# Products of ones on TensorE inside the waits of the recurrent layer, the linear attention and the 16-head attention

## Chip, core and metric

The kernel runs on one core of one Trainium2 chip, as one launch. The metric is the device time of that launch in microseconds; the time before is the median of three runs, 1260.48 us (1258.39 to 1263.32).

## What is computed

Twelve residual sublayers on an activation of 2 x 512 x 256 floats, in this order: FFN, recurrent layer, FFN; mixture, linear attention, mixture; mixture, 16-head attention, mixture; ternary FFN, 16-head attention with wide heads, ternary FFN. Every sublayer works on the layer norm of the running sum. The three that the change touches are these:

```python
# recurrent layer (x + ...)
xr, y = jnp.split(jnp.einsum('bsh,rh->bsr', x, W_xy), 2, axis=-1)
xc = _causal_conv1d(xr, conv_w, conv_b)
h = _rg_lru_scan(xc, _block_diag_linear(xc, ig_w, ig_b), _block_diag_linear(xc, ag_w, ag_b), a_param)
out = jnp.einsum('bsr,hr->bsh', jax.nn.gelu(y, approximate=False) * h, W_resid)
...
# linear attention (x + ...)
Q, K, V = jnp.split(_layernorm(X, ln_w, ln_b) @ W_in + b_in, 3, axis=-1)
A = jnp.sum(_cos_sim(_rope_half(K)) * V, axis=-2)
Y = (A[:, None, :] * _rope_half(Q)) @ W_out + b_out + X
...
# 16-head attention (x + ...), heads of 16
scores = jnp.where(causal, -jnp.inf, jnp.einsum('bhqd,bhkd->bhqk', q, k) * scale)
ctx = jnp.einsum('bhqk,bhkd->bhqd', jax.nn.softmax(scores, axis=-1), v)
out = ctx @ Wo.T + bo
```

## The kernel before

The 512 tokens of each of the two batch elements stand as four tiles of 128. A unit is one sublayer for one batch element, 24 in all; each engine has its own program, which goes through the units in order, written out by hand, and semaphores tie the programs together. No scheduler moves anything: the order on an engine is the order of the code. A float32 product is made of three products of fp32r halves (`mm3`, lines 282 to 284: high by high, low by high, high by low), so every operand is first split into a high half by ScalarE and a low half by VectorE.

The recurrent layer (units 2 and 3, `pe_rglru`, `act_rglru`, `dve_rglru`) handles both batch elements together. TensorE projects, then makes the gates' products; ScalarE makes eight sigmoids (`rg_sigm`), then decay and roots; VectorE makes the gate input (`rg_n`), `rg_m2`, the scan's input (`rg_in`), the scan (`rg_scan`) and the gated halves (`rg_glo`). Then TensorE's `out(0)` and `out(1)` make 24 products of 256 columns each into `acc`, banks 6 and 7, and VectorE adds them to the sum (line 459, `x_res0`, `x_res1`). `out(1)` also waits for the residual of the first batch element. `pe_T` (line 415) then transposes the normalised rows of the next unit, an FFN, in eight transposes of 128 x 128; ScalarE and VectorE split them, and the FFN's first products follow.

The linear attention (units 8 and 9, `pe_lin1`) makes K and V in 24 products of 512 columns, waits until VectorE has read them (`l_kv`), makes q in 18, sums over the tokens with a column of ones (line 1649, waits for `l_prod`), transposes for the next unit, and makes the output in 24 products of 256 columns once VectorE has split q times the sums (`l_qlo`).

The 16-head attention (units 14 and 15, `pe_att2`) makes q, k and v, then goes head by head: scores of head h + 1 (line 1768, four products, tile `a_sk` and `a_sq`, filled by six copies on SP's queue for most heads), products of head h - 1 with v, transposes of head h's normalised exponentials (line 1818, ten). VectorE takes the minimum (line 1779), ScalarE the exponential, GpSimd normalises (line 1805), and the transposes go to SBUF through ScalarE (line 1834) and VectorE (line 1842). At head 0 there is no earlier head, so between the scores of head 1 and the transposes of head 0 TensorE has nothing to do.

Of the kernel before, what the change touches and what calls it, by code (L numbers as in the profile page):

```python
# [33 lines left out]
P = 128  # L34
# [3 lines left out]
TT = T // P  # L38
# [73 lines left out]
def build(nc, a, out, stop=N_UNITS):  # L112

    with ExitStack() as ctx:
# [61 lines left out]
        def f32(ap):  # L176
            return ap.bitcast(F32)
# [253 lines left out]
        def dve_T(v, u):  # L431
            if u >= stop:
                return
            b = u % 2
            for c in range(DC):
                v.wait_ge(sem("ln_hi"), 2 * u + c + 1)
                src = ps[:, T_bank(u) + c, :]
                if KIND[u] == LIN1:
                    v.tensor_scalar(lin_tmp[:, c, :], src, lin_cols[:, c:c + 1], lin_cols[:, 2 + c:3 + c],
                                    ALU.mult, ALU.add).then_inc(sem("l_tmp"), 1)  # L440
                    v.wait_ge(sem("l_tmp"), DC * b + c + 1)
                    src = lin_tmp[:, c, :]
                v.tensor_tensor(xl[:, b, c, :], src, f32(xh[:, b, c, :]), ALU.subtract).then_inc(sem("ln_lo"), 1)

        def pe_ready(pe, u):

# [852 lines left out]
        def pe_rglru(pe, u):  # L1299
# [35 lines left out]
            gates(1, 0)  # L1335
            gates(1, 1)
            pe.wait_ge(sem("rg_sigm"), 8)
            out(0)
            out(1)
            pe_T(pe, u + 2)  # L1340

        def act_rglru(s, u):
# [290 lines left out]
        def pe_lin1(pe, u):  # L1633
            b = u % 2
            pe.wait_ge(sem("w_split"), RAW0["lin1"] + 4)
            pe_ready(pe, u)
            for t in range(TT):
                mm3c(pe, ps[:, 2 + t, :], [xTt(b, c, t) for c in range(DC)], [rc(c * 2 * D, 2 * D) for c in range(DC)])\
                    .then_inc(sem("l_kvmm"), 1)
            for k in range(3):  # L1640
                if k == 0:
                    pe.wait_ge(sem("l_kv"), TT * b + 3)
                mm3c(pe, ps[:, 2 + k, :], [rc(L_Q + (c * 3 + k) * P, P) for c in range(DC)],
                     [xT(b, c) for c in range(DC)]).then_inc(sem("l_qmm"), 1)
            units_done(pe, u)
            pe.wait_ge(sem("l_prod"), TT * (b + 1))
            for c in range(DC):
                for t in range(TT):
                    last = pe.matmul(ps[:, 6, c:c + 1], lin_xn[:, b, t, c * P:(c + 1) * P], ones[:, 0:1],
                                     start=(t == 0), stop=(t == TT - 1))  # L1650
            last.then_inc(sem("l_sum"), 1)
            pe_T(pe, u + 1)
            pe.wait_ge(sem("l_qlo"), DC * (b + 1))
            for t in range(TT):
                last = mm3c(pe, acc(t), [(lin_qh[:, c, t * P:(t + 1) * P], lin_ql[:, c, t * P:(t + 1) * P])
                                         for c in range(DC)], [rc(L_WO + c * D, D) for c in range(DC)])
                if t % 2:
                    last.then_inc(sem("l_out"), 1)
# [202 lines left out]
        def pe_att2(pe, u):  # L1861
# [18 lines left out]
            def scores(h):  # L1880
                if h == 1:
                    pe.wait_ge(sem("a2_second"), 16 * 6 * (b + 1))
                else:
                    pe.wait_ge(sem(f"a2_stack{h % 2}"), 16 * 6 * ((n0 + h) // 2 + 1 - (h % 2) * (b + 1)))
                pe_scores(pe, n0 + h,
                          lambda i: a2_sq[0:3 * HD2, h % 2, i * P:(i + 1) * P], lambda n: a2_sk[0:3 * HD2, h % 2, 0:n])

            scores(0)

            def context(h):  # L1890
# [5 lines left out]
            for h in range(H):  # L1896
                f = f0 + 4 + 3 * h
                if h + 1 < H:
                    scores(h + 1)
                if h > 0:  # L1900
                    context(h - 1)
                pe_transpose_p(pe, n0 + h, h % 2, a2_p, [0, 1, 2], [f - 2, f - 1, f] if h else [f0 + 4, f0 + 2, f0 + 3])
            context(H - 1)
            pe.wait_ge(sem("at_flo"), f0 + 4 + 3 * H)
# [925 lines left out]
```

## Time and profile before

| what | us |
|---|---|
| median of three runs | 1260.48 |
| lowest, highest | 1258.39, 1263.32 |
| the profiled execution's own time | 1263.04 |
| its span, first to last instruction | 1261.2 |
| TensorE (PE) busy in it | 1091.8 (87%) |
| VectorE (DVE) busy | 849.2 (67%) |
| ScalarE (ACT) busy | 609.0 (48%) |
| GpSimd (POOL) busy | 558.2 (44%) |
| mean granted clock of TensorE | 0.940 of full |

How to read the views quoted below. Times are in us from the span's start. A row of the timeline is: start, duration, engine, line, operation, output<-inputs, shape, count, and in brackets the idle time of that engine before it and what ended it. "Issue" means that it waited for nothing the profile shows. A row of the chain is: start, duration, what; a TensorE entry of the chain lasts from the end of the previous one to its own end, so in a run of equal products it is their spacing. A row of the stretches is: stretch, its length, then busy time and count for PE, PEld (weight loads), DVE, ACT and POOL, then the granted clock of TensorE as a share of full speed (0.50 is 1.2 GHz, 1.00 is 2.4 GHz), the DMA engines' busy share and GB/s. Matmuls are pipelined, so the durations of neighbouring ones overlap.

### The profile page before, as it was taken

How to read it: one execution, taken by the hardware profiler on the slowest of the kernel's cores; microseconds unless marked ns; L12 is line 12 of the kernel's file. 1: busy time of each engine (PE TensorE's matmuls, PEld its weight loads, DVE VectorE, ACT ScalarE, POOL GpSimd, SP SyncE). 2: the span in 40 equal slices, each digit the busy share in tenths (PEclk: the TensorE clock that was granted, in tenths of full speed). 3: DMA queues.
4: the chain of work that ended last, by engine and by line, in shares of the span. 5: the costliest groups of instructions: out<-in, count | busy, mean ns of one | idle time of the engine just before them, and what ended most of it. 6: DMA issues, size and time to landing. Idle time of an engine off the chain costs nothing.

```text
span 1261.2 us, 21660 instructions
## 1 busy us (share of the span) xinstructions
PE 1091.8 (87%) x6545; PEld 936.6 (74%) x6545; DVE 849.2 (67%) x2302; ACT 609.0 (48%) x1434; POOL 558.2 (44%) x666
## 2 busy tenths in 40 slices
PE   5887478999779989988989998992899998999995
PEld 4776367778557779867767777981799997899995
DVE  4577766778977756668768876565656565665666
ACT  2455734321114345567758754550455554555552
POOL 5576618750345440254524438124344442444430
PEclk9898879999889999989989997995899998999998
DMA  5125212230013033322512123432101010010100
GB/s 171 63 66 219 87 68 83 77 113 10 1 62 120 1 114 116 115 76 66 161 34 46 24 80 101 125 112 69 44 26 50 25 50 26 26 50 25 48 2 34
DMA packets 48450, 87.85 MB, mean 70 GB/s; under 512 B 9648, under 2 KB 28464, under 8 KB 47920
## 3 DMA queue, kind: packets, MB, share of 16 engines
q1 hardware_dynamic: 41232, 70.17, 17.5%
q0 software_dynamic: 5120, 13.83, 3.6%
q10 hardware_dynamic: 2016, 2.83, 0.6%
q8 instruction: 43, 0.70, 0.2%
q14 instruction: 39, 0.32, 0.1%
HBM read 61.24 MB, written 19.27 MB: 64 GB/s over the span
## 4 chain that ended last, share of the span: by engine, by line
PE 59%; DVE 21%; ACT 9%; issue 7%; POOL 3%; DMA 1%; SPq 0%; DVEq 0%; another core or an unknown queue 0%; POOLq 0%; ACTq 0%
PE ps L282 18%; PE ps L283 16%; PE ps L284 16%; PE ps L1818 4%; DVE a_ptl L1842 3%; DVE a_p L1779 2%; ACT a_p L1787 2%; ACT a_pth L1834 1%; PE ps L415 1%; DVE x L1560 1%; PE ps L856 1%; DVE stats L326 1%; DVE ffn_hf L726 1%; PE ps L875 1%; DVE ffn_hl L730 1%
## 5 line engine op out<-in xcount | busy, mean ns | idle before, releaser
L1805 POOL TENSOR_SCALAR a_p<-a_p,small 128x128 f32<-128x128 f32 (+3 forms) x256 | 132.6, 537 | 233.5 <-DVE small L1796 233.3
L1787 ACT ACTIVATE a_p<-a_p,small 128x128 f32<-128x128 f32 (+3 forms) x256 | 141.5, 554 | 74.6 <-DVE small L1779 72.4
L1842 DVE TENSOR_TENSOR a_ptl<-ps,a_pth 128x384 fp32r<-128x384 f32 (+1 forms) x192 | 106.6, 596 | 62.7 <-ACT a_pth L1834 62.2
L282 PE MATMUL ps<-xh,wh 128*128 128x512 f32 x304 | 126.3, 416 | 10.1 <-POOL wl L507 5.8
L283 PE MATMUL ps<-xl,wh 128*128 128x512 f32 x304 | 122.8, 404 | 0.0
L284 PE MATMUL ps<-xh,wl 128*128 128x512 f32 x304 | 122.4, 403 | 0.0
L1834 ACT ACTIVATE a_pth<-ps 128x384 fp32r<-128x384 f32 (+1 forms) x192 | 90.4, 523 | 57.6 <-PE ps L1818 57.5
L1779 DVE CUSTOM_DVE_ANT_0 a_p<-ps,maskrow 128x128 f32<-128x128 f32 (+3 forms) x256 | 111.6, 483 | 5.0 <-PE ps L284 2.1
L391 POOL TENSOR_TENSOR rstd<-veps,nhalf 128x4 f32<-128x4 f32 x24 | 25.2, 1051 | 160.8 <-DVE veps L335 160.8
L476 POOL TENSOR_TENSOR wl<-raw,wh 128x1024 fp32r<-128x1024 f32 (+1 forms) x66 | 91.9, 1392 | 5.5
L1818 PE MATMUL ps<-ident,a_p 128*128 128x128 f32 x640 | 86.6, 284 | 8.3 <-POOL a_p L1805 4.2
L282 PE MATMUL ps<-m_a,xh 128*128 x240 | 84.1, 350 | 4.8 <-DVE xl L1157 1.7
L474 POOL TENSOR_SCALAR wh<-raw 128x1024 fp32r<-128x1024 f32 (+1 forms) x66 | 46.7, 708 | 82.5 <-PE ps L284 82.3
L1818 PEld LDWEIGHTS ps<-ident,a_p 128*128 128x128 f32 x640 | 73.7, 146 | 11.4 <-POOL a_p L1805 5.5
L282 PEld LDWEIGHTS ps<-xh,wh 128*128 128x128 f32 x304 | 59.0, 194 | 25.4 <-POOL wl L507 7.7
L283 PE MATMUL ps<-m_b,xh 128*128 x240 | 73.3, 305 | 0.0
L284 PE MATMUL ps<-m_a,xl 128*128 x240 | 73.2, 305 | 0.0
L1238 POOL DMA_INDIRECT raw<-moe_y,m_pos x32 | 31.6, 986 | 91.1 <-DMA moe_y<-m_y 65.6
L415 PE MATMUL ps<-ident,xn 128*128 128x128 f32 x176 | 27.8, 310 | 49.2 <-issue 31.6
L284 PEld LDWEIGHTS ps<-xh,wl 128*128 128x128 f32 x304 | 58.8, 193 | 14.5
L1560 DVE SCALAR_TENSOR_TENSOR x<-ps,small,x 128x256 f32<-128x256 f32 x128 | 61.7, 482 | 8.6 <-PE ps L284 2.2
L283 PEld LDWEIGHTS ps<-xl,wh 128*128 128x128 f32 x304 | 58.9, 194 | 10.9
(368 smaller groups left out, 3438.3 us busy)
## 6 DMA issues: line engine op xcount, KB each, us to landing
raw<-in_w SPq DMA_DIRECT2D x32, 384.0 KB
raw<-in_qk SPq DMA_DIRECT2D x16, 512.0 KB
raw<-moe_x SPq DMA_DIRECT2D x60, 128.0 KB
moe_y<-m_y SPq DMA_DIRECT2D x60, 128.0 KB
m_raw<-in_ex SPq DMA_DIRECT2D x8, 608.0 KB, 7.7
m_raw<-in_ex POOLq DMA_DIRECT2D x8, 608.0 KB, 4.2
raw<-in_v SPq DMA_DIRECT2D x16, 256.0 KB
moe_x<-drh SPq DMA_DIRECT2D x8, 480.0 KB
```

What stands on the lines that cost most here:

```text
L282: pe.matmul(o, l[0], r[0], start=start, stop=False, skip_group_check=True)
L283: pe.matmul(o, l[0], r[1], start=False, stop=False, skip_group_check=True)
L284: return pe.matmul(o, l[1], r[0], start=False, stop=stop, skip_group_check=True)
L474: g.tensor_scalar(oh, raw[:, p, at:n], 1.0, 1.0, ALU.mult, ALU.mult).then_inc(sem("w_hi"), 1)
L476: g.tensor_tensor(ol, raw[:, p, at:n], f32(oh), ALU.subtract).then_inc(sem("w_split"), 1)
L1560: v.scalar_tensor_tensor(out=xt, in0=ps[:, 2 + t, e * D:(e + 1) * D], scalar=w_moe1[:, t, 2 * k + e:2 * k + e + 1], in1=xt, op0=ALU.mult, ...
L1779: v.tensor_tensor_reduce(p[:, par, P_AT[i]:P_AT[i + 1]], ps[:, bank, at:at + KEYS[i]], maskrow[:, T - KEYS[i]:T], 1.0, -NEG, ALU.add, ALU.min,
L1787: s.activation(p[:, par, P_AT[i]:P_AT[i + 1]], p[:, par, P_AT[i]:P_AT[i + 1]], ACT.Exp, bias=h_nmx[:, par, i:i + 1], scale=scale, accum_ou ...
L1805: g.tensor_scalar(pp, pp, h_inv[:, par, i:i + 1], 1.0, ALU.mult, ALU.mult).then_inc(sem("at_norm"), 1)
L1818: last = pe.transpose(ps[:, banks[f], at:at + P], p[:, par, P_AT[i] + kb * P:P_AT[i] + (kb + 1) * P], ident[:, :])
L1834: s.activation(dst, ps[:, bank, 0:cols], func, **how).then_inc(sem("at_fhi"), 1)
L1842: ins = v.tensor_tensor(dst, ps[:, bank, 0:cols], f32(hi), ALU.subtract)
```

## The change

A helper `pe_warm` makes n products of a 128 x 128 tile of ones (bf16, `onesb`) with itself, read four times over as 512 columns, into a bank of PSUM that nobody reads before it is next written. It is called in three places, 133 products in all. In the recurrent layer 6, 6, 8, 8, 6, 8 and 6 stand ahead of `out(0)`, behind waits for the semaphores named above as these are raised; 4 and 5 stand ahead of `out(1)`, and 8 between `out(1)` and the transposes of the next unit, all into bank 2. In each unit of the linear attention 9 stand ahead of the wait for `l_kv`, 5 ahead of the sums and 6 between the transposes and the output, into bank 7; the wait for the residuals of the units before moves in front of the nine. In each unit of the 16-head attention 5 stand ahead of the scores of head 0 (bank 3) and 9 ahead of the transposes of head 0 (bank 0). The new fills are computed on operands that are constant, and nothing else is changed.

```diff
--- before.py
+++ after.py
@@ -441,6 +441,13 @@
                     v.wait_ge(sem("l_tmp"), DC * b + c + 1)
                     src = lin_tmp[:, c, :]
                 v.tensor_tensor(xl[:, b, c, :], src, f32(xh[:, b, c, :]), ALU.subtract).then_inc(sem("ln_lo"), 1)
+
+        def pe_warm(pe, n, bank):
+
+            pe.wait_ge(sem("const_ob"), 1)
+            for _ in range(n):
+                pe.matmul(ps[:, bank, :], onesb[:, :], onesb[:, :].rearrange("p (o n) -> p o n", o=1).to_broadcast([P, TT, P]),
+                          start=True, stop=True, skip_group_check=True)
 
         def pe_ready(pe, u):
 
@@ -1335,8 +1342,18 @@
             gates(1, 0)
             gates(1, 1)
             pe.wait_ge(sem("rg_sigm"), 8)
+            pe_warm(pe, 6, 2)
+            for name, count, n in (("rg_n", 3, 6), ("rg_m2", 1, 8), ("rg_m2", 2, 8), ("rg_m2", 4, 6), ("rg_in", 2, 8),
+                                   ("rg_scan", 2, 6)):
+                pe.wait_ge(sem(name), count)
+                pe_warm(pe, n, 2)
             out(0)
+            for name, count, n in (("rg_in", 4, 4), ("rg_scan", 4, 5)):
+                pe.wait_ge(sem(name), count)
+                pe_warm(pe, n, 2)
             out(1)
+            pe.wait_ge(sem("x_res0"), 8)
+            pe_warm(pe, 8, 2)
             pe_T(pe, u + 2)
 
         def act_rglru(s, u):
@@ -1639,9 +1656,12 @@
                     .then_inc(sem("l_kvmm"), 1)
             for k in range(3):
                 if k == 0:
+                    units_done(pe, u)
+                    pe_warm(pe, 9, 7)
                     pe.wait_ge(sem("l_kv"), TT * b + 3)
                 mm3c(pe, ps[:, 2 + k, :], [rc(L_Q + (c * 3 + k) * P, P) for c in range(DC)],
                      [xT(b, c) for c in range(DC)]).then_inc(sem("l_qmm"), 1)
+            pe_warm(pe, 5, 7)
             units_done(pe, u)
             pe.wait_ge(sem("l_prod"), TT * (b + 1))
             for c in range(DC):
@@ -1650,6 +1670,7 @@
                                      start=(t == 0), stop=(t == TT - 1))
             last.then_inc(sem("l_sum"), 1)
             pe_T(pe, u + 1)
+            pe_warm(pe, 6, 7)
             pe.wait_ge(sem("l_qlo"), DC * (b + 1))
             for t in range(TT):
                 last = mm3c(pe, acc(t), [(lin_qh[:, c, t * P:(t + 1) * P], lin_ql[:, c, t * P:(t + 1) * P])
@@ -1885,6 +1906,7 @@
                 pe_scores(pe, n0 + h,
                           lambda i: a2_sq[0:3 * HD2, h % 2, i * P:(i + 1) * P], lambda n: a2_sk[0:3 * HD2, h % 2, 0:n])
 
+            pe_warm(pe, 5, 3)
             scores(0)
 
             def context(h):
@@ -1899,6 +1921,8 @@
                     scores(h + 1)
                 if h > 0:
                     context(h - 1)
+                else:
+                    pe_warm(pe, 9, 0)
                 pe_transpose_p(pe, n0 + h, h % 2, a2_p, [0, 1, 2], [f - 2, f - 1, f] if h else [f0 + 4, f0 + 2, f0 + 3])
             context(H - 1)
             pe.wait_ge(sem("at_flo"), f0 + 4 + 3 * H)
```

TensorE's order at the start of the 16-head attention, first before, from the last product of v to the transposes of head 0 (`a_sk`, `a_sq`: stacked k and q; `a_p`: exponentials):

```order
L284 MATMUL ps<-rch,xl 128x256
L1768 MATMUL ps<-a_sk,a_sq 128x128 [waits a2_stack0]
...
L1768 MATMUL ps<-a_sk,a_sq 128x128 [waits at_nmx,a2_second]
...
L1768 MATMUL ps<-a_sk,a_sq 128x512 [waits at_nmx]
L1818 MATMUL ps<-ident,a_p 128x128 [waits at_flo,at_norm]
```

and the same place now:

```order
L284 MATMUL ps<-rch,xl 128x256
L449 MATMUL ps<-onesb 128x512 [waits const_ob]
L449 MATMUL ps<-onesb 128x512 x4
L1789 MATMUL ps<-a_sk,a_sq 128x128 [waits a2_stack0]
...
L1789 MATMUL ps<-a_sk,a_sq 128x128 [waits at_nmx,a2_second]
...
L1789 MATMUL ps<-a_sk,a_sq 128x512 [waits at_nmx]
L449 MATMUL ps<-onesb 128x512 [waits const_ob]
L449 MATMUL ps<-onesb 128x512 x8
L1839 MATMUL ps<-ident,a_p 128x128 [waits at_flo,at_norm]
```

Nothing is moved; five and nine products of ones stand in between, and they wait only for the ones to be written, long before (`const_ob`).

TensorE's order from the last product of `out(1)` of the recurrent layer to the first product of the next FFN, as it is now (before, the two rows of `onesb` were not there):

```order
L284 MATMUL ps<-rch,rg_cl 128x256
L449 MATMUL ps<-onesb 128x512 [waits const_ob,x_res0]
L449 MATMUL ps<-onesb 128x512 x7
L415 MATMUL ps<-ident,xn 128x128 [waits ln_lo,ln_xn,ident_in]
L415 MATMUL ps<-ident,xn 128x128 x7
L282 MATMUL ps<-xh,wh 128x512 [waits w_gu,ln_lo]
```

The eight products of ones stand ahead of the transposes, which wait for the normalised rows (`ln_xn`).

## Rows read from the trace of the kernel before

**Rows 1.** Stretches: recurrent layer's wait, and the last low stretch of the linear attention.
```profile
146.10:166.60 20.50, 5.46 (x24) 5.19 (x24) 19.16 (x24) 11.30 (x18) 5.90 (x7) 0.50 0.13 38
361.15:367.95 6.80, 3.50 (x17) 3.22 (x16) 4.90 (x7) 2.23 (x4) 2.98 (x4) 0.50 0.00 0
```

**Rows 2.** Chain: products of 512 columns (two), then of 256 columns (two).
```profile
178.04 0.43 PE ps L283
...
181.19 0.24 PE ps L283
...
342.14 0.21 PE ps L284
...
344.47 0.12 PE ps L284
```

**Rows 3.** Timeline: last sigmoid, first and last product of `out(0)`, VectorE's residual.
```profile
144.36 0.69 ACT L1368 ACTIVATE rg_ga<-ps,rgp 128x512 f32<-128x512 f32 x1 [0.75 <-remote]
160.97 0.55 PE L282 MATMUL ps<-rch,rg_ch 128*128 128x256 f32 x1 [18.78 <-issue]
166.01 0.41 PE L284 MATMUL ps<-rch,rg_cl 128*128 128x256 f32 x1
166.81 1.41 DVE L459 SCALAR_TENSOR_TENSOR x<-ps,x 128x256 f32<-128x256 f32 x4
```

**Rows 4.** Timeline: transposes inside the recurrent layer and behind it, first FFN product.
```profile
127.43 1.07 PE L415 MATMUL ps<-ident,xn 128*128 128x128 f32 x8 [3.48 <-issue]
...
173.89 1.94 PE L415 MATMUL ps<-ident,xn 128*128 128x128 f32 x8 [2.46 <-issue]
177.25 0.79 PE L282 MATMUL ps<-xh,wh 128*128 128x512 f32 x1 [1.41 <-DVE xl L443]
```

**Rows 5.** Stretch inside the recurrent layer with transposes.
```profile
124.00:130.00 6.00, 2.45 (x14) 1.88 (x14) 4.13 (x7) 4.93 (x10) 4.48 (x6) 1.00 1.01 376
```

**Rows 6.** Timeline: linear attention, first unit.
```profile
327.14 0.79 PE L282 MATMUL ps<-xh,rch 128*128 128x512 f32 x1 [3.23 <-DVE lin_kv L1705]
335.31 1.92 PE L1649 MATMUL ps<-ones,lin_xn 128*128 128x1 f32 x16 [2.23 <-DVE lin_xn L1723]
340.70 0.58 PE L282 MATMUL ps<-rch,lin_qh 128*128 128x256 f32 x1 [1.79 <-DVE lin_ql L1744]
345.14 0.40 PE L282 MATMUL ps<-rch,xh 128*128 128x512 f32 x1
345.33 0.76 DVE L459 SCALAR_TENSOR_TENSOR x<-ps,x 128x256 f32<-128x256 f32 x2 [0.83 <-PE ps L284]
```

**Rows 7.** Timeline: linear attention, second unit, and the router's first product.
```profile
360.28 1.16 PE L415 MATMUL ps<-ident,xn 128*128 128x128 f32 x8
364.73 0.58 PE L282 MATMUL ps<-rch,lin_qh 128*128 128x256 f32 x1 [3.29 <-DVE lin_ql L1744]
369.10 0.40 PE L282 MATMUL ps<-xh,rwh 128*8 128x512 f32 x1
```

**Rows 8.** Timeline: 16-head attention, first unit: scores of head 0, transposes of heads 0 to 2.
```profile
546.79 0.91 PE L1768 MATMUL ps<-a_sk,a_sq 48*128 48x128 f32 x4 [1.18 <-DMA a_sk<-a_kh]
552.18 2.39 PE L1818 MATMUL ps<-ident,a_p 128*128 128x128 f32 x10 [2.13 <-POOL a_p L1805]
559.35 1.28 PE L1818 MATMUL ps<-ident,a_p 128*128 128x128 f32 x10
563.85 1.28 PE L1818 MATMUL ps<-ident,a_p 128*128 128x128 f32 x10
```

**Rows 9.** Timeline: 16-head attention, second unit: transposes of heads 0 and 1.
```profile
650.88 2.40 PE L1818 MATMUL ps<-ident,a_p 128*128 128x128 f32 x10 [2.11 <-POOL a_p L1805]
658.19 1.28 PE L1818 MATMUL ps<-ident,a_p 128*128 128x128 f32 x10
```

**Rows 10.** Timeline: SP's issue of the last copy of a stack.
```profile
550.81 0.59 SPq L2045 DMA_DIRECT2D a_sk<-a_kh  x1
```

**Rows 11.** Chain: the landing of such a copy, in the second unit.
```profile
643.07 2.42 DMA a_sk<-a_kh
```

## The prediction

> **What bounds the kernel now.** I read the granted clock by stage first, then the order of time around every place where the clock is low and TensorE has been idle, and there who waits for TensorE when it resumes. Three stages matter. In the recurrent layer TensorE stands still for 18.78 us [rows 3] and its clock is at the lower of its two levels (0.50, that is 1.2 of 2.4 GHz) over the whole stretch of 20.50 us [rows 1]. In the linear attention it is low again after short pauses; in the last 6.80 us of it TensorE is busy for 3.50 us, all at 0.50 [rows 1]. At the start of the 16-head attention, in each of its two units, the ten transposes of head 0 take 2.39 us where those of head 1 take 1.28 us [rows 8]. What the level costs is read from neighbouring steps: a product of 512 columns follows the last after 0.43 us low and 0.24 us high, one of 256 columns after 0.21 and 0.12 us [rows 2]. So nothing the change adds can shorten a wait; what it can do is make TensorE quicker where it resumes, and that counts only where somebody then waits for TensorE.
>
> **The fills themselves.** 133 products of ones with 512 columns are added: 65 in the recurrent layer, 20 in each of the two linear-attention units, 14 in each of the two attention units. No row shows a bf16 product of 512 columns; the nearest are the fp32r ones, so I take 0.24 us at the high level and 0.43 at the low one [rows 2]. At 0.24 us each batch lies in idle time of TensorE: 48 ahead of the first output product are 11.5 us in a gap of 18.78 [rows 3]; 8 ahead of the transposes 1.9 in 2.46 [rows 4]; 9, 5 and 6 in the linear attention 2.2, 1.2 and 1.4 in 3.23, 2.23 and 1.79 [rows 6]; 5 and 9 in the attention 1.2 and 2.2 in 1.18 and 2.13 [rows 8]. I cost them at nothing; if that cover is gone, because they run at 0.43, it is the slower rival below. They wait only for semaphores that other engines raise, and the work queued behind them on TensorE waits for later ones of the same chain; no engine waits for a fill, and none issues a DMA.
>
> **Recurrent layer, inside: nothing.** The first output product (24 products of 256 columns) runs low from 160.97 and its last starts at 166.01 and takes 0.41 [rows 3]. High it would end some 2 us earlier. But its reader, VectorE's residual at 166.81, starts without a pause behind VectorE's own work [rows 3], so it can't start earlier. The second product waits for that residual. Gain 0.
>
> **Recurrent layer to the next FFN.** The eight transposes that follow take 1.94 us from 173.89, and the first FFN product starts at 177.25 [rows 4]. Eight transposes at the high level take 1.16 us [rows 7]: 0.8 less, in the chain transposes, ScalarE, VectorE, TensorE. The first seven FFN products then run at 0.43 instead of 0.24 [rows 2]: 7 x 0.19 = 1.3. Together 2.1 at most. Only the transposes stand between the fills and the FFN, with a pause on both sides, so the clock may fall once more just there; then 0.5 is left. I take 1.6.
>
> **Linear attention, first unit.** The q products and the sums of ones feed a chain in which VectorE is never idle, so they give nothing when quicker. The output product starts at 340.70 and the next work of TensorE at 345.14, 4.44 us for 24 products of which the first fifteen or so are low; high they are 24 x 0.12 = 2.9. VectorE's second half of the residual waits 0.83 us for it [rows 6]. That idle time is all that can be won: 0 to 0.8, since the pause of more than 2 us ahead of the sums [rows 6] leaves room for the clock to fall before the fills behind the transposes. I take 0.6.
>
> **Linear attention, second unit.** Here the router's products stand right behind the output product on TensorE and VectorE waits for both, so the whole 369.10 - 364.73 = 4.37 against 2.9 counts: 1.5 at most [rows 7]; 0 if the clock falls in the pause of 3.29 us ahead of it, of which six fills cover 1.4. I take 1.0.
>
> **Attention, both units.** From the transposes of head 0 to those of head 1 it is 559.35 - 552.18 = 7.17 us, from head 1 to head 2 563.85 - 559.35 = 4.50 [rows 8]; in the second unit 658.19 - 650.88 = 7.31 [rows 9]. The work per head is the same and the chain (transposes, ScalarE, VectorE, products) goes through TensorE, so at the high level up to 2.7 and 2.8 us go. Late next are the scores of head 2, whose operands come by six copies from SP's queue: the last is issued from 550.81 for 0.59 us, and such a copy lands 2.42 us behind its issue, so at 553.8, where the quick transposes would end at 552.18 + 1.2 = 553.4 [rows 8, 10, 11]: 0.4 is lost. I take 2.2 for each; the floor is -0.3, if the clock falls all the same and nine slow fills stand ahead of the transposes.
>
> **A rule against it.** The clock fell at 361.15 [rows 1] right behind the sums and eight transposes at 360.28 [rows 7]. The Trainium skill ("TensorE: Matmul & The Clock Gate", Part 4: PE-mode transpose) says that transposes do not count as busy for the clock the way products do. By that rule the FFN would start low, and so would the second linear unit's output, in spite of the fills beside the transposes. The trace speaks half against it: from 124.00 to 130.00 TensorE first stood still for 3.48 us and then made eight transposes and six products, and the clock stayed at 1.00 [rows 4, 5].
>
> **Sum.** 1.6 + 0.6 + 1.0 + 2.2 + 2.2 = 7.6 us. The profiled execution took 1263.04 us (span 1261.2 and 1.8 around it), 2.6 above the median of the three runs, 1260.48. Against its own time the sum is 1255.4; against the median, which I predict, 1252.9, so 1253. The upper ends add to 2.1 + 0.8 + 1.5 + 2.7 + 2.8 = 9.9: 1250.6.
>
> **The rivals.** (1) Transposes do not hold the clock: the 1.3 at the FFN and the 1.0 of the second linear unit go, 7.6 - 2.3 = 5.3, time 1255.2. For it: the fall at 361.15; against it: [rows 5]. (2) The fills are too few at some places: the gaps between the five fills, the two short groups of scores and the nine fills remain, and if the clock falls there in both attention units, their 4.4 shrink to some 0.5; 3.7 us are left, time 1256.8. For it: in the attention the fills just fill the gap of 1.18 us, and the scores are small products. (3) The gain is hidden anyway: the FFN is paced by GpSimd's splitting of weights and the attention by GpSimd's gathers, and what TensorE wins is waited away; then under 1 us is left, time 1260. Against it: GpSimd is released by TensorE at both places. (4) Slower: the clock does not take products of ones for work. Then each runs at 0.43 us where the clock has fallen. The 48 fills can't start before the last sigmoid ends at 144.36 + 0.69 = 145.05 and need 20.6 us, to 165.7 instead of 160.97; the output product ends at some 171.1, where VectorE wants it at 166.81: +4.3. In the attention 9 x 0.43 = 3.9 against a gap of 2.13: +1.7, twice; in the linear attention 6 x 0.43 = 2.6 against 1.79: +0.8. Sum +8.5: 1269. It decides from the point where nine fills take more than the gap, 0.24 us each. For it: no row shows such a product. Against it: wherever TensorE worked densely, whatever the operands, the level rose.
>
> **How the numbers follow.** A difference of about 0.5% (6.3 us) is what a measurement of this kernel can tell from no change. Forecast (all sums near the taken values, 1250.6 to 1256) 0.60; rival 1 0.12; rival 2 0.14; rival 3 0.07; rival 4 0.07. The forecast's own range lies across the bound of 1254.2; about five sixths of it are below. So faster by over 0.5% is 0.60 x 5/6 plus a little of rival 1, 0.52; slower 0.06; the rest, 0.42, within. The range reaches from the upper ends with half a microsecond for the run, 1250, over the forecast and rivals 1 and 2 with 1.7 us for the runs' spread, 1258.5; rivals 3 and 4 and some tails are left out.
>
> **What would show it.** In the changed profile: granted clock 1.00 over most of the recurrent layer from 150 on; the transposes of head 0 at about 1.2 to 1.3 us and head 0 to head 1 below 5.2 us in both units; the output products of the linear units at about 2.9 us; the first FFN product behind the recurrent layer followed after 0.24 us. The residual of the recurrent layer should start as before relative to VectorE's work. Fills of 0.43 us with the transposes of head 0 starting late would show rival 4; a fall of the clock between fills and head 0 rival 2; quick TensorE with the same ends of stages rival 3. The forecast is wrong if fills hold no level, or if the clock falls for reasons that the rows of one execution don't show.

## The result, and the profile after

The changed kernel took 1258.15 us (median of 20 runs, 1254.9 to 1264.31), the kernel before 1262.72 (20 runs beside them, 1257.95 to 1267.24): ratio 0.997, 95% interval 0.9957 to 0.9982. By the medians 4.6 us are won, by the ratio 3.8, between 2.3 and 5.4; the prediction had 7.6. Its profiled execution took 1257.32 us, span 1255.5, mean granted clock 0.964 (before: 1263.04, 1261.2, 0.940).

First the stretches of the changed kernel that answer to [rows 1] and to the start of the FFN. After the span of the stretch come busy time and count of PE, PEld, DVE, ACT and POOL, then the granted clock, DMA share and GB/s:

```profile
146.10:166.60 20.50, 14.14 (x72) 7.00 (x70) 20.17 (x24) 10.29 (x16) 7.34 (x7) 1.00 0.13 39
173.40:180.30 6.90, 4.70 (x24) 3.81 (x25) 1.75 (x3) 3.50 (x6) 0.39 (x1) 1.00 0.57 216
```

Products of ones do count for the clock: the recurrent layer's wait, 0.50 throughout in [rows 1], is now at 1.00. The timeline there (start, duration, engine, line, operation) answers to [rows 3] and [rows 4]:

```profile
161.04 0.39 PE L282 MATMUL ps<-rch,rg_ch 128*128 128x256 f32 x1 [1.10 <-DVE rg_cl L1482]
166.94 1.41 DVE L466 SCALAR_TENSOR_TENSOR x<-ps,x 128x256 f32<-128x256 f32 x4
171.40 1.90 PE L449 MATMUL ps<-onesb 128*128 128x512 bf16 x8
174.03 1.06 PE L415 MATMUL ps<-ident,xn 128*128 128x128 f32 x8 [0.73 <-issue]
176.67 0.50 PE L282 MATMUL ps<-xh,wh 128*128 128x512 f32 x1 [1.57 <-DVE xl L443]
```

The transposes take 1.06 us instead of 1.94. VectorE's residual (L459 before, L466 now) starts without a pause behind VectorE's own work, 0.13 us later than before. The linear attention, first and second unit, against [rows 6] and [rows 7]:

```profile
335.08 2.55 PE L449 MATMUL ps<-onesb 128*128 128x512 bf16 x6
338.62 0.58 PE L282 MATMUL ps<-rch,lin_qh 128*128 128x256 f32 x1 [0.99 <-DVE lin_ql L1765]
...
359.19 2.76 PE L449 MATMUL ps<-onesb 128*128 128x512 bf16 x6
362.73 0.39 PE L282 MATMUL ps<-rch,lin_qh 128*128 128x256 f32 x1 [0.79 <-DVE lin_ql L1765]
365.65 0.39 PE L282 MATMUL ps<-xh,rwh 128*8 128x512 f32 x1
```

In both units the clock had fallen before the six fills, which took 0.43 to 0.46 us each. In the second it was back for the output product: 365.65 - 362.73 = 2.92 us to the router instead of 4.37; in the first it was not (the product starts with 0.58 as before). The attention, first and second unit, against [rows 8] and [rows 9]:

```profile
548.43 2.12 PE L449 MATMUL ps<-onesb 128*128 128x512 bf16 x9
550.92 1.31 PE L1839 MATMUL ps<-ident,a_p 128*128 128x128 f32 x10 [0.38 <-POOL a_p L1826]
555.46 1.28 PE L1839 MATMUL ps<-ident,a_p 128*128 128x128 f32 x10
558.33 0.50 PE L282 MATMUL ps<-a_pth,drh 128*128 128x512 f32 x1 [0.76 <-DVE a_ptl L1863]
560.79 1.28 PE L1839 MATMUL ps<-ident,a_p 128*128 128x128 f32 x10
...
646.49 3.50 PE L449 MATMUL ps<-onesb 128*128 128x512 bf16 x9
649.82 1.25 PE L1839 MATMUL ps<-ident,a_p 128*128 128x128 f32 x10
654.29 1.28 PE L1839 MATMUL ps<-ident,a_p 128*128 128x128 f32 x10
```

Head 0 to head 1 takes 4.54 and 4.47 us instead of 7.17 and 7.31. In the first unit the next step gives 0.8 us back: TensorE waits 0.76 us for VectorE, and head 1 to head 2 takes 560.79 - 555.46 = 5.33 us instead of 4.50. Nearly all that the prediction wanted to see at the edited places is there. The missing part is elsewhere, and one more view of the changed kernel shows where: the attention behind head 0, second unit then first:

```profile
662.81:699.90 37.09, 34.19 (x203) 26.92 (x201) 29.66 (x112) 29.45 (x88) 15.48 (x31) 0.95 0.19 42
562.92:641.08 78.16, 69.42 (x416) 55.65 (x417) 60.86 (x202) 53.04 (x151) 36.32 (x69) 0.98 0.34 97
```

Between the same instructions of VectorE the kernel before took 35.56 us at clock 1.00 and 77.13 at 0.98. Here nothing was edited, and 1.5 and 1.0 us are lost. In both units the loss has the same place, the context products of head 8 and the transposes behind them, first unit then second:

```profile
594.28 0.47 PE L282 MATMUL ps<-a_pth,drh 128*128 128x512 f32 x1 [1.38 <-DVE a_ptl L1863]
597.57 1.54 PE L1839 MATMUL ps<-ident,a_p 128*128 128x128 f32 x10
...
689.28 0.47 PE L282 MATMUL ps<-a_pth,drh 128*128 128x512 f32 x1 [1.38 <-DVE a_ptl L1863]
692.57 1.82 PE L1839 MATMUL ps<-ident,a_p 128*128 128x128 f32 x10
```

TensorE waits 1.38 us for VectorE each time, the clock falls at 594.7 and 690.3, and ten transposes that take 1.28 us elsewhere take 1.54 and 1.82. The wait alone does not make the fall. The first unit of the kernel before has the same one at head 8 (597.58), and the transposes behind it take 1.28 us; there the clock had fallen three heads earlier, behind a shorter wait, which the changed kernel does not repeat (0.3 us won between 566 and 600):

```profile
581.37 0.50 PE L282 MATMUL ps<-a_pth,drh 128*128 128x512 f32 x1 [0.77 <-DVE a_ptl L1842]
584.49 2.21 PE L1818 MATMUL ps<-ident,a_p 128*128 128x128 f32 x10
...
597.58 0.47 PE L282 MATMUL ps<-a_pth,drh 128*128 128x512 f32 x1 [1.37 <-DVE a_ptl L1842]
```

### The profile page after: what moved, and what is told of

Read it like the earlier page. It is cut to its first block, busy times and chain, and to the rows that moved or that the text cites. A ratio compares the mean times of both kernels' runs of the same rounds, so it can differ in the third digit from the quotient of the medians.

```text
span 1255.5 us, 21937 instructions
## 1 busy us (share of the span) xinstructions
PE 1109.5 (88%) x6678; PEld 935.1 (74%) x6678; DVE 851.7 (68%) x2302; ACT 610.1 (49%) x1434; POOL 561.1 (45%) x666
## 4 chain that ended last, share of the span: by engine, by line
PE 54%; DVE 18%; ACT 6%; issue 5%; POOL 2%; DMA 0%; SPq 0%; DVEq 0%; POOLq 0%; ACTq 0%
PE ps L282 16%; PE ps L284 15%; PE ps L283 15%; DVE a_ptl L1863 4%; PE ps L1839 3%; DVE a_p L1800 2%; ACT a_pth L1855 2%; ACT a_p L1808 2%; DVE x L1577 1%; PE ps L863 1%; PE ps L1605 1%; PE ps L882 1%; PE ps L415 1%; DVE m_b L779 1%; DVE stats L326 1%
## 5 line engine op out<-in xcount | busy, mean ns | idle before, releaser
L1839 PE MATMUL ps<-ident,a_p 128*128 128x128 f32 x640 | 83.1, 276 | 4.6 <-DVE a_ptl L1863 2.2
L1839 PEld LDWEIGHTS ps<-ident,a_p 128*128 128x128 f32 x640 | 71.0, 142 | 7.2 <-DVE a_ptl L1863 2.6
```

The costliest lines, as they stand in the source:

```text
L1839: last = pe.transpose(ps[:, banks[f], at:at + P], p[:, par, P_AT[i] + kb * P:P_AT[i] + (kb + 1) * P], ident[:, :])
```

## How stretches are compared over many traces

One pair of traces can't tell an effect from chance, so I cut VectorE's order of time at the same nine instructions in every trace and compare each stretch with the first trace of before. The cuts stand in that trace at 136.98 (L1426, start of the recurrent layer's VectorE work), 299.88 (L1560), 325.82 (L1705), 372.44 (L588), 544.64 (L1963), 565.97 (L1842), 643.10 (L1963), 666.71 (L1779) and 702.27 (L1796). For example, the second unit behind head 0 runs from 666.71 to 702.27 in before, 35.56 us, and from 662.81 to 699.90 in the changed kernel, 37.09: +1.53, which is +1.52 with unrounded times. Differences in us; n is the number of traces (among the unedited ones the first trace of before itself, at 0), "after" the three traces of the changed kernel:

| stretch | code unedited there | after, each | all with the change's fills there |
|---|---|---|---|
| recurrent layer to router, 137 to 300 | -0.50 (n 11; -2.43 to +1.92) | -2.21, -1.93, -1.30 | -1.46 (n 8; -2.21 to -0.31) |
| linear attention, 326 to 372 | -0.01 (n 9; -0.67 to +0.38) | -1.94, -1.22, -1.97 | -0.98 (n 7; -1.97 to +0.11) |
| attention, head 0, both units (545 to 566, 643 to 667) | +0.17 (n 7; -0.17 to +0.58) | -3.55, -3.61, -2.56 | -3.01 (n 6; -3.62 to -1.23) |
| attention, rest, both units (566 to 643, 667 to 702) | +0.15 (n 7; -0.48 to +0.77) | +2.55, +2.49, +3.40 | +2.78 (n 6; +0.99 to +4.81) |

The four stretches of the changed kernel, set against the unedited mean: 1.3 + 1.7 + 3.4 - 2.7 = 3.7 us won, of 4.6 measured by the medians and 3.8 by the ratio. Of the attention's 3.4 only 0.7 is left.

## The experiments

Kernels of one paragraph ran on one chip beside runs of the kernel before; ratios are to those, with 95% intervals. Edits are told against the changed kernel.

**One group of fills at a time.** e1_rec keeps the recurrent layer's 65, e2_lin the linear attention's 40, e3_att the attention's 28, e4_rec8 the last 8 of the recurrent layer:

```diff
 e1_rec:  without the pe_warm calls of pe_lin1 and pe_att2
 e2_lin:  without those of pe_rglru and pe_att2
 e3_att:  without those of pe_rglru and pe_lin1
 e4_rec8: as e1_rec, and also
-            pe_warm(pe, 6, 2)
-            for name, count, n in (("rg_n", 3, 6), ...):
...
             pe.wait_ge(sem("x_res0"), 8)
             pe_warm(pe, 8, 2)
```

> Only the 65 fills of the recurrent layer stay; the linear attention and the 16-head attention are as before. Theory 'own places' (each group of fills wins where it stands what one pair of traces showed, and nothing happens elsewhere): VectorE's order of time gains 1.6 to 2.1 us between the recurrent layer's residual and the next FFN, the median is 1.6 to 2.1 us below that of before. Theory 'given back' (the fills win there, but falls of the clock at places without fills come or get longer): the same gain at the FFN, less than 1 us left at the end. Theory 'luck of one execution' (the low stretches at places without fills come and go between executions, so that a pair of traces says little of the mean): low stretches at unedited places differ from those of before and of the changed kernel without order.

> Only the 20 fills in each of the two linear-attention units stay. 'Own places': 0.5 us won in the first unit and 1.6 in the second as in the trace of the changed kernel, median 1.6 to 2.1 below before. 'Given back': the same two gains, and TensorE low between 512 and 530 us where the trace of before has no fall and the changed kernel lost 2.2 us, so nothing or a loss at the end. 'Luck of one execution': first unit and second unit give other numbers than 0.5 and 1.6 here, since the clock falls elsewhere between the three batches of fills.

> Only the 14 fills in each of the two 16-head attention units stay. 'Own places': transposes of head 0 to those of head 1 in 4.5 us instead of 7.2 and 7.3, but the transposes of head 0 late where the nine fills run at the low level; 1.7 us won in each unit, median 3.4 us below before. 'Given back': the same, and in each unit a fall of the clock at head 8, where the changed kernel lost 1.3 and 1.5 us: median 0.5 to 1 us below before. 'Luck of one execution': in the trace the nine fills run at 0.22 us in one unit and 0.39 in the other without regard to which, and the low stretches behind head 2 lie elsewhere again.

> Only the 8 fills behind the recurrent layer's second output product stay, ahead of its eight transposes; the 57 fills ahead of the two output products are gone. If these 8 do all that the recurrent layer's fills do for the time (the prediction costs the quicker output products at nothing): the transposes take about 1.1 us instead of 1.94, the first FFN products follow after 0.24 us, median as with all 65 (1.6 to 2.1 us below before). If the 57 are needed to bring the clock up: the 8 run at 0.43 us, the transposes take 1.9 us and start no earlier, the FFN starts low, no difference from before, or up to 1 us slower where 8 x 0.43 = 3.4 us exceed the gap of 2.46.

Measured (before 1262.19): e1_rec 1263.62, ratio 1.0006 (0.999 to 1.0022); e2_lin 1259.58, 0.9977 (0.9962 to 0.9992); e3_att 1259.47, 0.9979 (0.9966 to 0.9993); e4_rec8 1261.67, 0.9997 (0.9978 to 1.0017). The parts give +0.8, -2.9, -2.6, together -4.7: the recurrent layer, forecast at 1.6, shows nothing in the time. Its place in e2_lin, where no fill stands in that layer:

```profile
128.38 1.94 PE L415 MATMUL ps<-ident,xn 128*128 128x128 f32 x8 [3.47 <-issue]
...
176.52 1.06 PE L415 MATMUL ps<-ident,xn 128*128 128x128 f32 x8 [0.98 <-issue]
179.16 0.50 PE L282 MATMUL ps<-xh,wh 128*128 128x512 f32 x1 [1.57 <-DVE xl L443]
```

The quick transposes and the quick FFN start, which the prediction wanted to buy, are there for nothing; instead the transposes of 127.43 in [rows 4] are slow, behind the same pause (3.47, before 3.48). Most traces of unedited code show the one fall or the other. In e3_att the attention's account is that of "given back": 3.5 us won at head 0, 2.4 lost behind it. Its second unit behind head 0, in the view by stretches, is at clock 0.95 as in the changed kernel:

```profile
665.10:701.97 36.87, 34.09 (x202) 26.93 (x201) 29.70 (x112) 29.38 (x88) 15.48 (x31) 0.95 0.19 42
```

In its first unit the timeline shows the fall:

```profile
580.46 0.50 PE L282 MATMUL ps<-a_pth,drh 128*128 128x512 f32 x1 [0.75 <-DVE a_ptl L1849]
585.79 0.50 PE L282 MATMUL ps<-a_pth,drh 128*128 128x512 f32 x1 [0.77 <-DVE a_ptl L1849]
589.23 1.88 PE L1825 MATMUL ps<-ident,a_p 128*128 128x128 f32 x10
```

It lies behind two waits of 0.75 us, ahead of the context products of heads 5 and 6, and the transposes after them take 1.88 us. e4_rec8 can't be told from e1_rec.

**Fills at the waits that follow, doubled fills, and parts together.** e5_att_h8 adds to e3_att fills at head 8; e6_att2x doubles e3_att's; e7_linatt is the change without the recurrent layer's; e8_recT adds to e1_rec fills in that layer's first pause:

```diff
 e5_att_h8 (to e3_att):
             def context(h):
+                if h == 8:
+                    pe_warm(pe, 5, 7)
 e6_att2x (to e3_att):
-            pe_warm(pe, 5, 3)
+            pe_warm(pe, 10, 3)
-                    pe_warm(pe, 9, 0)
+                    pe_warm(pe, 18, 0)
 e8_recT (to e1_rec):
             project(0)
+            pe_warm(pe, 12, T_bank(u + 1))
             pe_T(pe, u + 1)
```

> The attention's fills as in e3_att, and 5 more per unit (10 in all) ahead of head 8's context products, where TensorE waits some 1.4 us for VectorE's low part of the transposed weights. 'Given back': head 8 loses the 1.0 to 1.3 us in each unit that e3_att lost between 580 and 600 and between 685 and 702 because the clock falls behind that wait; with the fills it does not, VectorE's order of time keeps the 1.7 us that head 0 wins in each unit, and the median is some 2.3 us below that of e3_att (1259.47), about 1257. 'Luck of one execution': the falls at head 8 are not due to that wait; the clock falls a few heads earlier or later instead, median as e3_att.

> Only the attention's fills, each group doubled: 10 ahead of the first scores, 18 ahead of the transposes of head 0. The price of a fill: at 0.22 us 18 are 4.0 us in a gap of 2.13, so the transposes of head 0 come 1.9 us later than in e3_att in each unit, and 10 are 2.2 us in a gap of 1.18, up to 1.0 more where the scores' operands wait for nothing later; median 3.8 to 5.8 us above e3_att, 1263.3 to 1265.3. If the fills run low ahead of head 0, 0.39 us each, it is 18 x 0.39 = 7.0 us and 5 us late, 1269. If fills on the path cost nothing, as e3_att, 1259.5.

> The fills of the linear attention and of the 16-head attention, none in the recurrent layer. If the recurrent layer's 65 fills are worth nothing on the mean (their gain at the FFN stands in the trace of before alone, while two kernels without a change there show the same quick FFN start and a slow place at 122 to 137 us instead): as the changed kernel or a little faster, 1256.7 to 1258.2. If they are worth the forecast 1.6: 1259.8.

> The recurrent layer's 65 fills as in e1_rec, and 12 more in its beginning, in the 3.5 us pause behind the first projection, ahead of the eight transposes of the second half. In the trace of before the stretch from 122 to 137 us ran at the high level; in e2_lin, e3_att and e4_rec8, whose code is the same up to there, it ran low and took 2.0 us longer. If that fall follows from the pause, the 12 fills take it away, the stretch is as short as in the trace of before, and the median is 1 to 2 us below e1_rec (1263.62). If it comes and goes with the execution whatever stands in the pause: no difference from e1_rec.

Measured (before 1262.07): e5_att_h8 1256.53, 0.9959 (0.994 to 0.9979); e6_att2x 1261.4, 0.998 (0.9963 to 0.9996); e7_linatt 1261.0, 0.9996 (0.9978 to 1.0014); e8_recT 1264.75, 1.0014 (1.0 to 1.0028). The median of e5_att_h8 is what "given back" said, but its trace only half supports that: nothing was lost behind head 0 in the second unit, yet nothing either in e7_linatt, which has no fill at head 8; and in the first unit 0.95 us was lost, at heads 5 and 6, ahead of the fills. e6_att2x shows what a fill costs on the path: head 0's transposes wait for the fills, with no pause between.

```profile
549.60 4.06 PE L449 MATMUL ps<-onesb 128*128 128x512 bf16 x18
553.49 1.25 PE L1825 MATMUL ps<-ident,a_p 128*128 128x128 f32 x10
```

18 in 4.06 us are 0.23 us each. Against e3_att the head 0 stretches are 2.3 and 0.9 us longer, 3.2 together against an expected 3.8 to 5.8; the time is 1.9 us higher by the medians and level by the ratios. The direction is as expected, the size smaller. e8_recT decided nothing: its stretch from 122 to 137 was quick, but so it was in e1_rec without the 12 fills. e7_linatt misses both of its expectations: by the ratio it is 0.5 us below before, where its two groups alone gave 2.9 and 2.6. The parts do not add up, so little rests on the -4.7 above.

**More fills, and before again.** e9_att_h568 adds to e5_att_h8 three fills each ahead of the context of heads 5 and 6; e10_after_h8 is the whole change with e5_att_h8's; e11_before is the kernel before; e12_lin10 is e2_lin with 10 for 5 fills ahead of the sums:

```diff
 e9_att_h568 (to e5_att_h8):
-                if h == 8:
-                    pe_warm(pe, 5, 7)
+                if h in (5, 6, 8):
+                    pe_warm(pe, 5 if h == 8 else 3, 7)
 e12_lin10 (to e2_lin):
-            pe_warm(pe, 5, 7)
+            pe_warm(pe, 10, 7)
```

> As e5_att_h8, with 3 more fills ahead of the context products of heads 5 and 6 in each attention unit, where TensorE waits 0.75 us for VectorE. In after, e3_att, e5_att_h8 and e7_linatt the first attention unit gave back 1.0 to 1.2 us of the 1.8 won at head 0 between 566 and 600 us, in a stretch where the clock fell at 585 to 588 behind those two waits. If the waits are the cause: no fall there, the 1.0 us is kept, and VectorE's order of time stands about 1.8 us better at 600 than before; median about 1 us below e5_att_h8 (1256.53). If the fall comes whatever stands in the waits: +1.0 between 566 and 600 as in the four kernels. If fills there lie on the path: 3 x 0.22 = 0.7 per head is more than the wait leaves, some 0.2 us lost at each, with or without a fall.

> The whole change, and 5 fills per attention unit ahead of head 8's context products. If these keep the clock up there, the second attention unit gives back nothing between 685 and 702 us, where after lost 1.5 and e3_att 1.3: median 1 to 1.5 us below after (1258.15), about 1257. If the difference of e5_att_h8 to e3_att (2.9 us in the medians) was the scatter of runs: as after.

> The kernel before once more, for a second trace of it. 'Own places': its order of time agrees with the first trace within 0.5 us everywhere. 'Luck of one execution': places differ by 1 to 3 us though the code is the same, and among the places that the kernels without an edit there already showed: 122 to 137 (0 or +2.0), 160 to 186 (0 or -2.1), 240 to 300 (0 or +0.7), 326 to 347, 512 to 530, 800 to 900 and 1051 to 1070 (0 or -2.2).

> As e2_lin, with 10 instead of 5 fills ahead of the sums of ones in each linear-attention unit: 10 x 0.22 = 2.2 us, about the whole pause of 2.23 us in the first unit, two thirds of the 3.29 us in the second. In e2_lin and e7_linatt the second unit won nothing against the 1.0 forecast, and the clock had fallen behind the pause. If the uncovered half of the pause is the cause: the output products take 2.9 us in both units, 0.8 won between 326 and 347 and 1.5 between 360 and 372, median 1 to 2 us below e2_lin (1259.58). If not: as e2_lin, or later by up to 0.4 per unit where the fills run at the low level and reach past the pause.

Measured (before 1262.04): e9_att_h568 1255.87, 0.9946 (0.9932 to 0.9959); e10_after_h8 1257.32, 0.9956 (0.9943 to 0.997); e11_before 1262.41, one run; e12_lin10 1258.19, 0.9967 (0.9955 to 0.9979). In e9_att_h568 the two stretches behind head 0, second unit then first, read:

```profile
662.52:698.26 35.74, 34.36 (x213) 26.46 (x212) 29.64 (x112) 29.37 (x88) 15.47 (x31) 1.00 0.20 44
564.23:641.05 76.82, 70.90 (x427) 55.16 (x428) 60.84 (x201) 52.95 (x151) 36.32 (x69) 1.00 0.34 99
```

and the place where e3_att fell, in the timeline:

```profile
578.97 0.82 PE L449 MATMUL ps<-onesb 128*128 128x512 bf16 x3
582.25 1.28 PE L1825 MATMUL ps<-ident,a_p 128*128 128x128 f32 x10
584.30 0.82 PE L449 MATMUL ps<-onesb 128*128 128x512 bf16 x3
587.58 1.28 PE L1825 MATMUL ps<-ident,a_p 128*128 128x128 f32 x10
```

Clock 1.00 in both, transposes at 1.28 us, 35.74 and 76.82 us: nothing is given back. That is the first of the three expectations for this run; of the price in the third some 0.1 us at each of the two heads was seen, in the second unit alone. e10_after_h8 lost nothing in either unit (-0.31 and +0.02): with fills at head 8, both of the changed kernel's losses are gone. The fall behind heads 5 and 6, which cost e5_att_h8 0.95, did not come here; nor did it in any trace of the changed kernel. In the second unit the account is clear over all traces: between 667 and 702 us 1.3 to 1.5 us were lost in four of the six with the change's fills, and at most 0.2 in the six with fills at head 8 as well and in the seven with no attention fills. e12_lin10 does the same for the linear attention: the second unit's stretch (360 to 372) gains 1.47 us, and does so in all four kernels that have the ten (1.42 to 1.47); with five it gained 1.47 in the three traces of the changed kernel and nothing (+0.06 to +0.11) in the other four. e11_before went against the expectation of "luck": it agrees with the first trace of before within 0.4 us in every stretch of the table, and in those between.

**With and without the recurrent layer's fills; the best version.** e13_best is the change without the recurrent layer's fills, with the edits of e9_att_h568 and e12_lin10; e14_best_rec has those 65 too; e15_linatt and e16_after are e7_linatt and the changed kernel again.

> No fills in the recurrent layer; the linear attention's with 10 in place of the 5 as in e12_lin10; the attention's with those at heads 5, 6 and 8 as in e9_att_h568. If the two groups add up: e9_att_h568 was 6.2 us below before, e12_lin10 3.9, so 10 us below, 1252. If part of each was scatter: 1254 to 1256, still below after. In the trace the output products of the linear attention's second unit at 2.9 us, and nothing given back between 566 and 600 or 667 and 702 us.

> As e13_best, with the recurrent layer's 65 fills. If these are worth the forecast 1.6 us: 1.6 below e13_best. If the gain at the FFN is one that half of the executions have anyway and is given back in part at the router (0.7 us in every trace with the quick FFN start): level with e13_best within 1 us.

> The same kernel as e7_linatt again: the change without the recurrent layer's fills. If its 1261.0 was no scatter and the recurrent layer's fills count: some 2 to 3 us above e16_after. If the recurrent layer's fills are worth nothing: level with e16_after within 1 us, about 1258.

> The changed kernel again, on the same chip as the other three: 1257 to 1259. In a second trace of it, the losses at places without an edit (1.9 us between 512 and 530, 1.3 between 600 and 643, 1.5 between 685 and 702) are there again if the change causes them; if the execution's luck did, they are not, and others may be.

On this chip the kernel before took 1266.94, so only ratios compare with other paragraphs: e13_best 1259.98, 0.9939 (0.9915 to 0.9963), 7.0 us below before by the medians, where the two groups alone added up to 10; e14_best_rec 1257.15, 0.992 (0.9894 to 0.9945); e15_linatt 1265.04, 0.9982 (0.9965 to 0.9998); e16_after 1260.96, 0.9949 (0.9933 to 0.9966). In both pairs the 65 fills go with 2.8 and 4.1 us less. Their own stretch gives 1.0 over all traces (table: 1.46 - 0.50), and in e1_rec alone the time showed none of it. What they are worth lies between 0 and 4 us and stays open. Behind head 0, e15_linatt lost 4.8 us in the first unit, the most of any trace; e16_after lost 1.3 and 1.5 us (600 to 643, 685 to 702) as the first trace had; the 1.9 between 512 and 530 did not return.

Last pair, on another chip:

> The same kernel as e14_best_rec. If the extra fills keep what the change gives back: 2 to 4 us below e18_after, and in the trace nothing lost between 566 and 702 us but head 0's gains of 1.8 and 2 to 3 us kept, and 1.4 us won between 360 and 372. If the pair of before was scatter: level with e18_after.

> The changed kernel once more, beside e17_best_rec. In its trace 1.3 us lost between 600 and 643 and 1.5 between 685 and 702, as in the two traces of it so far, if the change causes them; its ratio to before 0.995 to 0.998.

e17_best_rec took 1254.8 us, 0.9941 (0.9927 to 0.9956), e18_after 1258.9, 0.9973 (0.996 to 0.9986), before 1262.47. The version with the extra fills beats both kernels: 4.1 us below the change, 7.7 below before. e18_after lost 1.3 and 1.4 us in the two places once more. e17_best_rec did not meet its expectation in the first unit: its nine fills ran low (3.47 us), head 0 won 0.7 instead of 1.8, and 0.5 was lost behind it. Head 8 of the second unit in its trace, against the 1.38 us wait and 1.82 us transposes of the changed kernel:

```profile
685.50 1.25 PE L449 MATMUL ps<-onesb 128*128 128x512 bf16 x5
686.95 0.48 PE L282 MATMUL ps<-a_pth,drh 128*128 128x512 f32 x1 [0.20 <-DVE a_ptl L1863]
689.21 1.28 PE L1839 MATMUL ps<-ident,a_p 128*128 128x128 f32 x10
```

Over the attention (545 to 702, the table's two lines added) the four traces with fills at heads 5, 6 and 8 stand at -4.09, -4.87, -4.70 and -3.00, the three of the changed kernel at -1.00, -1.12 and +0.84, the seven without fills at +0.31 on the mean.

## Why the prediction was wrong, point by point

**The step that failed is the attention's 4.4 us**: "Late next are the scores of head 2 ...: 0.4 is lost. I take 2.2 for each." Late next was not SP's queue. In the first unit it was VectorE, which cost 0.8 us at the next step; in the second the nine slow fills held head 0 up. So head 0's part came to 3.4 us in place of 4.4. Behind it stood a loss that the sum had at nothing: TensorE's clock fell at head 8 of both units, behind waits for VectorE of 1.38 us, in a stretch with no edit (in e3_att, e5_att_h8 and e7_linatt, in the first unit, behind waits of 0.75 us at heads 5 and 6). Behind head 0 the three traces of the changed kernel lost 2.7 us on the mean, which leaves 0.7. That difference of 3.7 is more than the miss of 3.0 by the medians, and about the 3.8 by the ratio. It is shown by adding fills in just these waits: over the attention e10_after_h8, the changed kernel with fills at head 8, stands at -4.11, and the four traces with fills at heads 5, 6 and 8 at -4.16 on the mean, against +0.31 without fills. That is the forecast sum, though not by the forecast's terms alone: in three of the four the second unit's nine fills also ran quick (2.12 us, not 3.50), and head 0 won 1 us more there. Why the clock falls at one wait and not at another of the same length is not settled. Two kernels without attention fills (e2_lin, e12_lin10) lost 1.2 us between 600 and 643 as the changed kernel did, and e7_linatt, with them, lost nothing in the second unit.

**The price of the fills**: right. 0.23 us at the high level (taken: 0.24), hidden, except the second unit's nine, which the clock caught (3.50 us, 0.39 each) and which held up head 0 as the floor of that term had it (in e18_after the first unit's nine too, 3.54 us).

**Recurrent layer, inside**: right. The output product starts at the high level and the residual not earlier.

**Recurrent layer to the FFN, 1.6**: mis-sized. The quick FFN start is worth just that: from 175.6 to 181.8 us (L443 to L726 of VectorE in before) 1.6 us are won in all eight traces with these 65 fills. But four of the eleven without them won it too, and whoever starts the FFN early mostly pays at the router (below). Up to the router the traces give 1.0, or 0.7 if the stretch is begun at 122 us instead of 137; neither is far clear of their scatter.

**Linear attention, 0.6 and 1.0**: in the changed kernel 1.7 together (1.71 on the mean, unedited 0.01), the size forecast, but with luck: it is all or nothing in the second unit, 1.47 or 0, and little in the first. e10_after_h8, the same code up to there, won nothing, and over the seven traces with these fills it is 1.0.

**Rivals.** The slower one is refuted by the 1.00 over the recurrent layer's wait. The transposes' rule would have started the FFN low; with eight transposes between fills and FFN the clock stayed at 1.00 (stretch from 173.40). So at that place the trace speaks against what the prediction drew from the rule of the Trainium skill ("TensorE: Matmul & The Clock Gate", Part 4: PE-mode transpose). In the linear attention the clock did fall once more behind the sums and transposes, ahead of the six fills. "Too few fills" gave the time nearest to the result, 1256.8, at the wrong place: not between the fills and head 0, but behind head 0, where the change has none. "Hidden anyway" holds at the router, for 0.6 to 0.7 us.

**The sum** rested on one execution of before. Its low stretches were taken as fixed at their places and all others as safe.

## To carry to other kernels

When fills raise the clock at one wait, go through the later waits of the same stage too, short ones of 0.75 us included: the changed kernel lost most of its gain there, and the kernels with such waits filled kept it, but for 0.5 us in one trace. Before a slow stretch is booked as a gain, look for it in a second trace of a kernel that is the same up to there but arrives a little earlier or later. Fills in waits are cheap (0.23 us each); fills past the end of a wait hold up the work behind them (18 in place of nine, in a gap of 2.13 us, cost head 0 some 3.2 us over both units).

## What the runs showed that I had not expected

**A gain lost behind GpSimd.** Thirteen of the traces win 0.9 us or more between 137 and 186 us; ten of them lose 0.57 to 0.71 us again between 240 and 300 (e13_best loses 0.68 there without that gain). The timeline of before at the router, and then that of e1_rec:

```profile
262.50 0.19 DVE L593 TENSOR_TENSOR small<-small 128x32 f32<-128x32 f32 x1
262.52 1.46 POOL L476 TENSOR_TENSOR rcl<-raw,rch 128x576 fp32r<-128x576 f32 x1
263.28 0.73 DVE L597 CAST small<-idx 128x8 f32<-128x8 uint32 x1
264.04 0.19 DVE L600 TENSOR_TENSOR small<-iota,small 128x32 f32<-128x32 f32 x1
```

```profile
261.80 1.43 POOL L483 TENSOR_TENSOR rcl<-raw,rch 128x576 fp32r<-128x576 f32 x1
261.88 1.40 DVE L600 TENSOR_TENSOR small<-small 128x32 f32<-128x32 f32 x1
264.07 0.19 DVE L607 TENSOR_TENSOR small<-iota,small 128x32 f32<-128x32 f32 x1
```

VectorE's small operation takes 0.19 us in before, where it starts just ahead of GpSimd's, and 1.40 in e1_rec, where it starts 0.08 us behind it and ends with it. In before a later cast, which takes 0.17 us in e1_rec, takes 0.73 and also ends with GpSimd's. The router goes on at 264.04 and 264.07, although it came 0.61 us earlier. The Trainium skill ("SBUF — State Buffer", Who interferes with whom) says that a VectorE instruction with two SBUF inputs contends with a GpSimd instruction that reads SBUF, that the ports the two share are an exclusive lock, and that the order of issue decides which one blocks; the rows of the small operation agree.

**The same code at another clock.** The same pause (3.47 and 3.48 us) and the same eight transposes ran at 1.94 us in e2_lin and at 1.07 in before, though no instruction up to there differs. The stretch from 105 to 137 us is 2.1 to 2.3 us longer in e2_lin, e3_att, e4_rec8 and e18_after than in either trace of before; the one from 1051 us to the end is 2.1 to 2.3 us shorter in nine of the twenty traces than in before. All three traces of the changed kernel are among the nine; whether the change has a part in that is not shown. These differences are as large as most effects of the change, and they lie where it touches nothing.
